# A graph layer's edge lists: one wide copy and a fused scale-and-add for each pack, and the upper source one-hot moved to ScalarE in two passes

## The chip, the cores and the metric

One core of a Trainium2 chip. The metric is the device time of one execution in microseconds (us), which is that of this core.

## The reference

A graph layer with residual and layer norm over N = 12,500 nodes of 128 features and E = 412,500 edges that are sorted by `dst`:

```python
x_i = x[src] * edge_weight[:, None]
x_j = x[dst]
h = relu(concat([x_i, x_j], 1) @ W1 + b1)
messages = h @ W2 + b2
out = zeros_like(x).at[dst].add(messages)
return layernorm(x + out)
```

## The kernel before

The product with W1 is taken out of the edges: a table A = x @ W1[0:128] and a table B = x @ W1[128:256] + b1 are made first, in DRAM. What is left for an edge is z = w * A[src] + B[dst], the ReLU, and a sum by `dst`. W2 is applied to sums of a window of nodes, not to edges.

The edges go two ways.

- **Blocks.** 280 blocks of 1024 edges. The row of A for each edge is fetched by GpSimd with indirect DMAs (L825, eight for a block, `rows`, a ring of eight blocks). B is spread by TensorE with one-hots that ScalarE makes (L935, L940; matmul L1592). VectorE makes z with eight fused multiply-adds (L1160, `z_ready`), ScalarE takes the ReLU (L957, `hid_ready`), TensorE sums with one-hots (L1602, `sum_edges`), ScalarE copies the sum out (L947, L950, `sum_out`), TensorE applies W2 (L1610, L1611, `messages`), VectorE adds to `sumT` (L1170).
- **Lists.** 33 lists of 3840 edges, without indirect DMA. A list is first placed: VectorE finds for each edge its kind (a pair of 128-node chunks of A; 50 kinds) and its rank within the kind (L1290 to L1309, `find_digits` and `find_places`, in 8 slices of 4 tiles), and TensorE puts its words into a slot (L1619, L1623, L1638). In the next body the slots are consumed in 13 **packs** of 4 kinds (the last has 2). For a pack, TensorE gathers rows of A by matmul with one-hots over 256 nodes (two chunks, three bf16 parts, 24 matmuls, L1669, into PSUM bank 4, `a_ps`), and rows of B (12 matmuls, L1683, into bank 5, `b_ps`). Both banks have one buffer. z is made from them in `slot_hid` (a ring of three), the ReLU is taken (L997), and TensorE adds the pack to the list's sum (L1692, `scatter_slots`). The A table is streamed from DRAM for each list (L634, 768 KB a pack, a ring of three), and the slots' node numbers are broadcast to all partitions (L626).

A body of the main loop is 8 **steps**; in step i each engine does block s = 8k + i, slice i of the list that is being placed, and the packs of the list before. Each engine's order is written out by hand, and all waits are on semaphores. Step 0 has no pack; step 1 starts the first two; steps 2 to 5 have two packs each; step 6 has three; step 7 has the last ones. At the turn of a body the finished list is read out, and VectorE prepares the next one (L1256 to L1282). TensorE's order in a step: ranks, `messages(s-1)`, B of block s+1 (L1592), first pack, `sum_edges(s)`, the other packs, placing. ScalarE's: `copy_sums(s-1)`, ReLU of block s, two passes for block s+2, the packs. VectorE's: digits, one-hots of block s+2 (L1149), z of block s, `add_sums(s-1)`, `find_places`, the packs. Ahead of the change a pack is, on ScalarE and VectorE:

```python
def weigh(k, q):                       # ScalarE, L982
    for j in range(pack_kinds(q)):
        last = nc.scalar.activation(slot_hid[:, q % 3, j, :], a_ps[:, j, :], ACT.Copy, scale=slot_w[...])
def spread_kinds(k, q):                # VectorE, L1322: two one-hots over the source, 128 nodes each
    for c in range(GROUP_CHUNKS):
        last = nc.vector.tensor_scalar(a_spread[:, q % 2, c, 0:n], slot_row[...], lane[:, c:c + 1], None, ALU.is_equal)
def add_slots(k, q):                   # VectorE, L1340
    nc.vector.tensor_tensor(slot_hid[...], slot_hid[...], b_ps[:, 0:n, :], ALU.add)
```

## Time and profile before

| | us |
|---|---|
| median of 3 runs (4118.38 to 4128.63) | 4118.64 |
| the profiled execution | 4117.14 |
| its span, first to last instruction | 4115.3 |
| TensorE busy | 3052.5 (74%) |
| VectorE busy | 2531.2 (62%) |
| ScalarE busy | 2178.0 (53%) |
| GpSimd busy | 2144.8 (52%) |
| mean granted TensorE clock | 0.826 of full |

The 1.8 us between span and profiled execution is start and end. No engine is busy all the time, so the busy shares don't name the bound. It has to be read from who waits for whom within a step. Engines in the profile: PE is TensorE, PEld its weight loads, DVE VectorE, ACT ScalarE, POOL GpSimd, SP SyncE.

### The profile page before, as it was taken

The numbers are of one execution on the slowest core, as the hardware profiler recorded it, in microseconds if no ns is written. First come the engines' busy times: TensorE is split into PE (matmuls) and PEld (weight loads), VectorE is DVE, ScalarE is ACT, GpSimd is POOL, SyncE is SP. The second block draws the span as 40 slices with busy tenths as digits, with TensorE's granted clock in tenths as the row PEclk, the third lists the DMA queues.
The fourth block names the chain that finished last, engine by engine and source line by source line (L and its number), as shares of the span: only waits on it lengthen the run. The fifth ranks groups of instructions, "written<-read, shape, count | busy, mean of one in ns | idle before, by whom it ended". The sixth has DMA issues, their size and how long they took to land. (4 is left out here: it accounts for less than half of the span.)

```text
span 4115.3 us, 107058 instructions
## 1 busy us (share of the span) xinstructions
PE 3052.5 (74%) x34321; PEld 2867.8 (70%) x34321; DVE 2531.2 (62%) x7095; ACT 2178.0 (53%) x5496; POOL 2144.8 (52%) x2288
## 2 busy tenths in 40 slices
PE   6557877777777777777777777777777777777874
PEld 5446777677777777777777767767777777776773
DVE  3666566666666665666666666656666666666545
ACT  4545555555555555555555555555555555555556
POOL 4545555555555555555555555555555555555540
PEclk8658888888888888888888888888888888888885
DMA  8666666666666666666666666666666666666644
GB/s 257 188 180 187 177 172 185 181 177 176 168 172 168 173 169 173 175 179 186 172 177 171 172 174 174 168 169 179 181 174 181 186 172 175 177 173 172 180 128 125
DMA packets 941475, 722.41 MB, mean 176 GB/s; under 512 B 205674, under 2 KB 902248, under 8 KB 940961
## 3 DMA queue, kind: packets, MB, share of 16 engines
q1 hardware_dynamic: 867898, 563.59, 49.5%
q0 software_dynamic: 71680, 146.94, 13.1%
q8 instruction: 332, 5.44, 0.6%
q10 hardware_dynamic: 1383, 4.95, 0.3%
q14 instruction: 182, 1.49, 0.1%
HBM read 676.15 MB, written 39.00 MB: 174 GB/s over the span
## 5 line engine op out<-in xcount | busy, mean ns | idle before, releaser
L825 POOL DMA_INDIRECT rows<-A_tab,src_now x2240 | 2127.2, 950 | 1793.2 <-DMA src_now<-col_src 742.1
L1669 PE MATMUL bank<-spare,arrays 128*128 128x128 bf16 x9900 | 765.3, 245 | 710.5 <-ACT spare L989 695.9
L1669 PEld LDWEIGHTS bank<-spare,arrays 128*128 128x128 bf16 x9900 | 693.1, 111 | 763.8 <-issue 628.2
L1602 PE MATMUL bank<-arrays 128*128 128x64 f32 x4480 | 663.8, 311 | 1.5 <-issue 1.0
L1602 PEld LDWEIGHTS bank<-arrays 128*128 128x128 f32 x4480 | 635.7, 226 | 15.9 <-issue 13.4
L957 ACT ACTIVATE arrays<-arrays 128x1024 f32<-128x1024 f32 x280 | 295.8, 1056 | 637.9 <-DVE arrays L1160 624.1
L980 ACT ACTIVATE arrays<-arrays 128x512 bf16<-128x512 bf16 (+1 forms) x429 | 263.0, 613 | 664.6 <-issue 638.0
L1160 DVE SCALAR_TENSOR_TENSOR arrays<-rows,meta_now,bank 128x128 f32<-128x128 f32 x2240 | 601.1, 342 | 3.7 <-PE bank L1592 3.7
L1345 DVE TENSOR_TENSOR spare<-spare,bank 128x512 f32<-128x512 f32 (+1 forms) x429 | 286.2, 667 | 444.7 <-ACT spare L989 440.2
L1692 PE MATMUL bank<-spare 128*128 128x128 f32 x3300 | 537.5, 315 | 0.0
L1692 PEld LDWEIGHTS bank<-spare 128*128 128x128 f32 x3300 | 480.8, 224 | 0.0
L989 ACT ACTIVATE spare<-bank,spare 128x128 f32<-128x128 f32 x1650 | 464.4, 360 | 26.0 <-PE bank L1669 23.6
L1328 DVE TENSOR_SCALAR arrays<-arrays,lane 128x512 bf16<-128x512 bf16 (+1 forms) x858 | 273.2, 363 | 293.8 <-PE bank L1669 289.0
L1683 PE MATMUL bank<-spare,arrays 128*128 128x128 bf16 x4950 | 396.9, 237 | 15.3 <-DVE spare L1345 15.1
L1336 DVE TENSOR_TENSOR spare<-bank,spare 128x512 f32<-128x512 f32 (+1 forms) x429 | 285.2, 665 | 173.7 <-PE bank L1692 173.4
L1683 PEld LDWEIGHTS bank<-spare,arrays 128*128 128x128 bf16 x4950 | 359.9, 108 | 25.5 <-issue 17.5
L1592 PE MATMUL bank<-b_part,spread 64*128 64x128 bf16 x6720 | 281.5, 241 | 36.7 <-DVE arrays L1160 23.1
L975 ACT ACTIVATE arrays<-arrays,lane 128x512 bf16<-128x512 bf16 (+1 forms) x429 | 301.2, 702 | 7.9 <-DMA arrays<-slot_tab 4.8
L1302 DVE TENSOR_TENSOR spare<-arrays,bank 128x1000 bf16<-128x1000 bf16 (+1 forms) x264 | 296.8, 1124 | 0.0
L997 ACT ACTIVATE spare<-spare 128x512 f32<-128x512 f32 (+1 forms) x429 | 267.5, 624 | 38.4 <-DVE spare L1345 38.4
L1592 PEld LDWEIGHTS bank<-b_part,spread 64*128 64x128 bf16 x6720 | 228.1, 107 | 60.0 <-issue 25.8
L1170 DVE TENSOR_TENSOR sumT<-sumT,bank 128x64 f32 x280 | 62.1, 222 | 330.8 <-PE bank L1611 328.4
(156 smaller groups left out, 3410.7 us busy)
## 6 DMA issues: line engine op xcount, KB each, us to landing
spare<-A_tab SPq DMA_DIRECT2D x396, 768.0 KB
arrays<-slot_tab SPq DMA_DIRECT2D x396, 256.0 KB
rows<-A_tab,src_now POOLq DMA_INDIRECT x2240
at_row<-at_tab SPq DMA_DIRECT2D x560, 64.0 KB
b_part<-B_tab SPq DMA_DIRECT2D x560, 48.0 KB
spare<-A_tab SPq DMA_DIRECT2D x66, 192.0 KB
B_tab<-arrays SPq DMA_DIRECT2D x24, 384.0 KB, 2.8
A_tab<-spare SPq DMA_DIRECT2D x24, 384.0 KB, 2.7
```

What stands on the lines that cost most here:

```text
L825: nc.gpsimd.indirect_dma_start(out=rows[:, slot, t, :], out_offset=None, in_=A_tab, in_offset=bass.IndirectOffsetOnAxis(ap=src_now[:, slot ...
L957: nc.scalar.activation(here, here, ACT.Relu).then_inc(hid_ready, 1)
L975: nc.scalar.activation(b_apart[:, 0:n], slot_row[:, q % 4, 1, 0:n], ACT.Square, bias=lane[:, 2:3]).then_inc(b_apart_ready, 1)
L989: last = nc.scalar.activation(slot_hid[:, q % 3, j, :], a_ps[:, j, :], ACT.Copy, scale=slot_w[:, 4 * q + j:4 * q + j + 1])
L1160: last = nc.vector.scalar_tensor_tensor(out=hid[:, slot % 2, t, :], in0=rows[:, slot, t, :], scalar=meta_now[:, slot % RING, 1, t:t + 1], ...
L1302: nc.vector.tensor_tensor(load[:, i % 2, 0:n, :, :], digits[:, i % 2, 0:n, :].unsqueeze(3).broadcast_to((P, n, KINDS, WORDS)), word_ps[:, ...
L1345: nc.vector.tensor_tensor(slot_hid[:, q % 3, 0:n, :], slot_hid[:, q % 3, 0:n, :], b_ps[:, 0:n, :], ALU.add).then_inc(slot_z, 1)
L1592: last = nc.tensor.matmul(pre_ps[:, h * HALF + i, :], spread[half, slot % 2, i, :], b_part[half, slot, part, :], start=(part == 0), stop=( ...
L1602: last = nc.tensor.matmul(win_ps[:, 0:WINDOW], hid[:, slot % 2, t, :], onehot[:, slot, t, :], start=(t == 0), stop=(t == TILES - 1))
L1669: last = nc.tensor.matmul(a_ps[:, j, :], a_spread[:, q % 2, c, j * P:(j + 1) * P], a_pack[:, q % 3, 2 * j + c, part, :], start=(c == 0 and ...
L1683: last = nc.tensor.matmul(b_ps[:, j, :], b_spread[:, q % 2, j * P:(j + 1) * P], b_list[:, part, :], start=(part == 0), stop=(part == 2))
L1692: last = nc.tensor.matmul(list_ps, slot_hid[:, q % 3, j, :], slot_hot[:, q % 2, j, :], start=False, stop=False, skip_group_check=True)
```

## The change

For a pack, three things change, and one more for the placing of a list.

1. ScalarE no longer scales A in four instructions (`weigh`). It copies the B rows out of PSUM in one instruction of 128x512 (`copy_b`), and VectorE makes z with four fused multiply-adds that read A from PSUM (`add_slots`). So PSUM's B bank is free after a copy by ScalarE, and its A bank after VectorE.
2. Of the two one-hots over the source, the upper one (`a_spread[:, :, 1, :]`) is made by ScalarE in two passes, Square(row - node) and then Relu(1 - that), as it makes the B one-hot. `gather_a` has to wait for it (`a_late_ready`).
3. The orders change. TensorE gathers B first, then scatters the earlier pack, then gathers A. ScalarE takes the ReLU of the earlier pack, copies B of the *next* pack, then makes the one-hots. VectorE adds first, then makes the slots' one-hot, then the source one-hot.
4. The digits of all 30 tiles of a list are kept, so that `find_digits` waits for nothing and the ranks of a slice take five matmuls of one width in place of eight.

```diff
-            def weigh(k, q):
-
-                act.wait_ge(a_gathered, k * PACKS - PACKS + q + 1)
-                act.wait_ge(slots_read, k)
+                act.wait_ge(a_apart_ready, k * PACKS - PACKS + q + 1)
+                hold(act, a_gathered, k * PACKS - PACKS + q - 1 if q >= 2 else k * PACKS - PACKS)
+                act.sem_inc(go, 1)
+                nc.scalar.activation(a_spread[:, q % 2, 1, 0:n], a_apart[:, 0:n], ACT.Relu, bias=1.0,
+                                     scale=-1.0).then_inc(a_late_ready, 1)
+
+            def copy_b(k, q):
+
+                act.wait_ge(b_gathered, k * PACKS - PACKS + q + 1)
                 hold(act, list_scattered, k * PACKS - PACKS + q - 2 if q >= 3 else k * PACKS - PACKS)
-                for j in range(pack_kinds(q)):
-                    last = nc.scalar.activation(slot_hid[:, q % 3, j, :], a_ps[:, j, :], ACT.Copy,
-                                                scale=slot_w[:, 4 * q + j:4 * q + j + 1])
-                last.then_inc(weighed, 1)
+                n = pack_kinds(q)
+                nc.scalar.copy(slot_hid[:, q % 3, 0:n, :], b_ps[:, 0:n, :]).then_inc(b_copied, 1)
...
                         for j in pack_steps(i):
+                            if 0 <= j - 1 < PACKS:
+                                hidden_slots(k, j - 1)
+                            if 0 <= j + 1 < PACKS:
+                                copy_b(k, j + 1)
                             if j + 2 < PACKS:
                                 spread_slots(k, j + 2)
-                            if 0 <= j < PACKS:
-                                weigh(k, j)
-                            if 0 <= j - 1 < PACKS:
-                                hidden_slots(k, j - 1)
...
-                for c in range(GROUP_CHUNKS):
-                    last = nc.vector.tensor_scalar(a_spread[:, q % 2, c, 0:n], slot_row[:, q % 4, 0, 0:n],
-                                                   lane[:, c:c + 1], None, ALU.is_equal)
-                last.then_inc(a_spread_ready, 1)
+                nc.vector.tensor_scalar(a_spread[:, q % 2, 0, 0:n], slot_row[:, q % 4, 0, 0:n], lane[:, 0:1], None,
+                                        ALU.is_equal).then_inc(a_spread_ready, 1)
...
-                n = pack_kinds(q)
-                dve.wait_ge(weighed, k * PACKS - PACKS + q + 1)
-                dve.wait_ge(b_gathered, k * PACKS - PACKS + q + 1)
-                nc.vector.tensor_tensor(slot_hid[:, q % 3, 0:n, :], slot_hid[:, q % 3, 0:n, :], b_ps[:, 0:n, :],
-                                        ALU.add).then_inc(slot_z, 1)
+                dve.wait_ge(a_gathered, k * PACKS - PACKS + q + 1)
+                dve.wait_ge(b_copied, k * PACKS - PACKS + q + 1)
+                for j in range(pack_kinds(q)):
+                    here = slot_hid[:, q % 3, j, :]
+                    last = nc.vector.scalar_tensor_tensor(out=here, in0=a_ps[:, j, :], scalar=slot_w[:, 4 * q + j:4 * q + j + 1],
+                                                          in1=here, op0=ALU.mult, op1=ALU.add)
+                last.then_inc(slot_z, 1)
...
             def pack_step(k, j):
                 if 0 <= j + 1 < PACKS:
-                    gather_a(k, j + 1)
+                    gather_b(k, j + 1)
                 if 0 <= j - 1 < PACKS:
                     scatter_slots(k, j - 1)
                 if 0 <= j + 1 < PACKS:
-                    gather_b(k, j + 1)
+                    gather_a(k, j + 1)
```

How the orders move is seen in three places. First ScalarE in a step with two packs, from the second pass of the block's one-hot (L940 before, L943 after) over one pack. Before, `spare` and `arrays` hold the pack's tiles and `bank` is PSUM; L975 and L980 are the two passes of the B one-hot, L989 `weigh`, L997 the pack's ReLU:

```order
L940 ACTIVATE spread,count_all<-apart 128x512 [waits apart_ready,pre_ready]
L975 ACTIVATE arrays<-arrays,lane 128x512 [waits b_spread_ready,row_loaded2]
L980 ACTIVATE arrays<-arrays 128x512 [waits b_gathered,b_apart_ready]
L989 ACTIVATE spare<-bank,spare 128x128 [waits list_scattered,slots_read,a_gathered]
L989 ACTIVATE spare<-bank,spare 128x128 x3
L997 ACTIVATE spare<-spare 128x512 [waits slot_z]
```

and of the change, the same place, one pack (L1005 is the ReLU, L999 `copy_b`, L978 and L981 the two Squares, L986 and L991 the two Relus; behind the step's last pack comes `copy_sums`, L950 and L953):

```order
L1005 ACTIVATE spare<-spare 128x512 [waits slot_z]
L999 COPY spare<-bank 128x512 [waits list_scattered,b_gathered]
L978 ACTIVATE arrays<-arrays,lane 128x512 [waits b_spread_ready,row_loaded3]
L981 ACTIVATE arrays<-arrays,lane 128x512 [waits a_late_ready]
L986 ACTIVATE arrays,spare<-arrays 128x512 [waits list_counted,b_gathered,b_apart_ready]
L991 ACTIVATE arrays<-arrays 128x512 [waits a_apart_ready,a_gathered]
```

The pack's first instruction used to be a one-hot and is now the ReLU; nothing on ScalarE waits for A's rows at its head any more, but `copy_b` waits for B's rows of the pack that comes next. Second, TensorE in such a step, before:

```order
L1592 MATMUL bank<-b_part,spread 128x128 [waits z_ready,block_loaded1,spread_ready]
L1669 MATMUL bank<-spare,arrays 128x128 [waits weighed,pack_loaded2,a_spread_ready]
L1692 MATMUL bank<-spare 128x128 [waits slot_hidden,hot_ready]
L1683 MATMUL bank<-spare,arrays 128x128 [waits slot_z,b_spread_ready]
L1602 MATMUL bank<-arrays 128x64 [waits sum_added,hid_ready,oh_ready]
```

and of the change (L1615 is `messages`, L1597 B of the next block, L1689 `gather_b`, L1698 the scatter, L1675 `gather_a`, L1607 `sum_edges`):

```order
L1615 MATMUL bank<-win_sum,w_sb 128x64 [waits sum_out]
L1597 MATMUL bank<-b_part,spread 128x128 [waits z_ready,block_loaded1,spread_ready]
L1689 MATMUL bank<-spare,arrays 128x128 [waits b_copied,b_spread_ready]
L1698 MATMUL bank<-spare 128x128 [waits slot_hidden,hot_ready]
L1675 MATMUL bank<-spare,arrays 128x128 [waits pack_loaded2,slot_z,a_late_ready,a_spread_ready]
L1607 MATMUL bank<-arrays 128x64 [waits sum_added,hid_ready,oh_ready]
```

`gather_a` moved behind the scatter and waits for VectorE's z in place of ScalarE's `weighed`. Third, VectorE behind `find_places` (its last is L1309 before, L1315 after). Before:

```order
L1309 TENSOR_TENSOR spare<-bank,arrays 128x512 [waits placing]
L1328 TENSOR_SCALAR arrays<-arrays,lane 128x512 [waits a_gathered,row_loaded0]
L1328 TENSOR_SCALAR arrays<-arrays,lane 128x512
L1336 TENSOR_TENSOR spare<-bank,spare 128x512 [waits list_scattered]
L1345 TENSOR_TENSOR spare<-spare,bank 128x512 [waits b_gathered,weighed]
```

and of the change (L1349 the fused multiply-adds, L1339 the slots' one-hot, L1332 the source one-hot):

```order
L1315 TENSOR_TENSOR spare<-bank,spare 128x512 [waits placing]
L1349 SCALAR_TENSOR_TENSOR spare<-bank,spare 128x128 [waits b_copied,a_gathered]
L1349 SCALAR_TENSOR_TENSOR spare<-bank,spare 128x128 x3
L1339 TENSOR_TENSOR spare<-bank,spare 128x512 [waits list_scattered]
L1332 TENSOR_SCALAR arrays<-arrays,lane 128x512 [waits a_gathered,row_loaded0]
```

The z of the pack went from the end of its group to the head, directly behind `find_places`.

## Rows read from the trace of the kernel before

The eight windows of rows 4 run from the start of one block's ReLU (L957) to that of the next: first step 1 of a body, then steps 2 to 7, and last step 0 of the next body.

**Rows 1.** The page, part 1: busy time of each engine.

```profile
PE 3052.5 (74%) x34321; PEld 2867.8 (70%) x34321; DVE 2531.2 (62%) x7095; ACT 2178.0 (53%) x5496; POOL 2144.8 (52%) x2288
```

**Rows 2.** Groups by line: busy us, mean ns | idle before, releasers.

```profile
L825 POOL DMA_INDIRECT rows<-A_tab,src_now x2240 | 2127.2, 950 | 1793.2 <-DMA src_now<-col_src 742.1 <-issue 646.4 <-DVE arrays L1160 400.6
L1669 PE MATMUL bank<-spare,arrays 128*128 128x128 bf16 x9900 | 765.3, 245 | 710.5 <-ACT spare L989 695.9 <-DVE arrays L1328 11.0 <-issue 0.2
...
L989 ACT ACTIVATE spare<-bank,spare 128x128 f32<-128x128 f32 x1650 | 464.4, 360 | 26.0 <-PE bank L1669 23.6 <-issue 2.5
...
L975 ACT ACTIVATE arrays<-arrays,lane 128x512 bf16<-128x512 bf16 (+1 forms) x429 | 301.2, 702 | 7.9 <-DMA arrays<-slot_tab 4.8
...
L1345 DVE TENSOR_TENSOR spare<-spare,bank 128x512 f32<-128x512 f32 (+1 forms) x429 | 286.2, 667 | 444.7 <-ACT spare L989 440.2 <-PE bank L1683 1.1 <-issue 0.6
...
L980 ACT ACTIVATE arrays<-arrays 128x512 bf16<-128x512 bf16 (+1 forms) x429 | 263.0, 613 | 664.6 <-issue 638.0 <-PE bank L1683 19.3
...
L886 ACT COPY rows<-bank 128x512 f32<-128x512 f32 (+1 forms) x25 | 14.5, 579 | 4.7 <-PE bank L1533 3.0
```

**Rows 3.** Line L1656, the first matmuls of a list's turn.

```profile
L1656 PE MATMUL bank<-ident,spare x66: 269/383/422, 286.6 to 3879.7; 128*50 128x128 f32 x66
```

**Rows 4.** Windows of a body: us, PE, PEld, DVE, ACT, POOL busy, PEclk, DMA, GB/s.

```profile
1988.55:1996.10 7.55, 7.24 (x96) 6.83 (x95) 6.67 (x19) 5.52 (x12) 5.26 (x6) 0.88 0.81 202
1996.10:2010.25 14.15, 9.83 (x130) 9.46 (x129) 9.26 (x23) 7.98 (x21) 9.86 (x12) 0.88 0.78 213
2010.25:2026.73 16.48, 12.87 (x148) 12.43 (x146) 9.39 (x23) 8.50 (x23) 9.42 (x10) 0.79 0.72 188
2026.73:2041.87 15.14, 11.51 (x148) 11.13 (x146) 9.31 (x23) 8.50 (x22) 6.66 (x8) 0.89 0.68 183
2041.87:2055.65 13.78, 10.15 (x148) 9.77 (x146) 9.30 (x23) 8.50 (x23) 6.96 (x8) 1.00 0.69 204
2055.65:2075.77 20.12, 14.79 (x190) 14.19 (x188) 11.07 (x27) 10.94 (x30) 12.94 (x14) 0.92 0.45 123
2075.77:2093.11 17.34, 10.88 (x101) 9.57 (x100) 9.44 (x42) 6.87 (x18) 9.47 (x11) 0.79 0.55 156
2093.11:2101.40 8.29, 8.29 (x63) 7.71 (x61) 5.88 (x16) 3.08 (x7) 0.10 (x1) 0.50 0.56 149
```

**Rows 5.** Timeline within two steps: start, us, engine, line [idle before <-releaser].

```profile
2031.86 2.72 PE L1669 MATMUL bank<-spare,arrays 128*128 128x128 bf16 x24 [3.44 <-ACT spare L989]
...
2036.18 1.95 PE L1602 MATMUL bank<-arrays 128*128 128x64 f32 x16
...
2038.33 1.50 PE L1669 MATMUL bank<-spare,arrays 128*128 128x128 bf16 x24 [0.19 <-ACT spare L989]
2038.58 0.23 ACT L947 COPY win_sum<-bank 128x64 f32<-128x64 f32 x1
2038.67 0.38 ACT L950 ACTIVATE fold_count<-fold,count_all 128x64 f32<-128x64 f32 x1
...
2039.69 2.15 DVE L1160 SCALAR_TENSOR_TENSOR arrays<-rows,meta_now,bank 128x128 f32<-128x128 f32 x8
...
2040.61 0.83 PE L1683 MATMUL bank<-spare,arrays 128*128 128x128 bf16 x12
...
2041.87 1.06 ACT L957 ACTIVATE arrays<-arrays 128x1024 f32<-128x1024 f32 x1 [2.83 <-DVE arrays L1160]
...
2042.16 0.42 PE L1610 MATMUL bank<-win_sum,w_sb 128*128 128x64 f32 x2
...
2042.93 0.22 DVE L1170 TENSOR_TENSOR sumT<-sumT,bank 128x64 f32 x1 [1.09 <-PE bank L1611]
2043.07 0.35 DVE L1299 TENSOR_TENSOR spare<-arrays,bank 128x200 f32<-128x200 bf16 x1
...
2045.44 0.61 DVE L1328 TENSOR_SCALAR arrays<-arrays,lane 128x512 bf16<-128x512 bf16 x2
...
2045.74 1.12 ACT L989 ACTIVATE spare<-bank,spare 128x128 f32<-128x128 f32 x4
```

75 lines of the change are left out of this document (39 added, 36 removed).

## The prediction

> **What bounds the kernel now.** I read the engines' busy shares first. None is above 74% [rows 1], so no engine is the bound by its work alone, and the groups have to say who waits. TensorE stands idle for 710.5 us ahead of `gather_a` (L1669), nearly all of it for `weigh` on ScalarE (L989) [rows 2]. VectorE stands idle for 444.7 us ahead of `add_slots` (L1345), for the same line. GpSimd's 1793.2 us idle is no bound: a block is eight fetches of 950 ns with 0.3 us of issue between them (646.4 us over 2020 of them), 10 us, or 80 us for a body.
>
> A body is (3879.7 - 286.6) / 32 = 112.3 us long [rows 3]. The windows [rows 4] split it by step: 7.6 us for step 1, 14.2, 16.5, 15.1 and 13.8 us for the four steps with two packs, 20.1 with three, 17.3 for step 7 and the turn, 8.3 for step 0. At full clock TensorE's work in a two-pack step is 10.2 us (the window with PEclk 1.00, which lasts 13.8), VectorE's 9.3, ScalarE's 8.5. So there are 3 to 6 us in each such step in which the three wait for each other.
>
> The timeline says why [rows 5]. In each two-pack step TensorE waits once for 3.44 us. `gather_a` of the step's first pack may not start before `weigh` has emptied the one A bank, and `weigh` stands behind all that ScalarE does first: it waits for z of the block (the ReLU L957 was held up 2.83 us by VectorE), makes the block's one-hot and then a pack's one-hot. VectorE in turn can't go on to the next block before it has added, behind `weigh`. That is a ring: z of the block, ReLU, one-hots, `weigh`, gather, `weigh`, add, z. After such a wait the granted clock is often at the lower of its two levels (1.2 against 2.4 GHz): the gather behind the 3.44 us wait took 2.72 us, the one behind a 0.19 us wait 1.50 [rows 5]; PEclk of the steps varies from 0.79 to 1.00 [rows 4].
>
> **The change, costed.** Its busy time alone speaks against it. ScalarE per pack: four weighings removed (464.4 / 429 = 1.08 us), added a copy of 128x512 from PSUM (579 ns by L886, the same form), a Square (702) and a Relu (613) [rows 2]: +0.81 us, 350 us in all. VectorE per pack: the add (667 ns) and one of two one-hots (the pair takes 0.61) go, and four multiply-adds come. L1160 has the same form with the PSUM operand on the other side: eight in 2.15 us at 342 ns each, so 0.26 from start to start, and four make 1.12 us [rows 2, 5]: +0.15 us. TensorE: the same columns in fewer matmuls for the ranks, nothing.
>
> The Trainium skill, "ScalarE: Activation LUTs", section "Rules for kernel authors", would leave such work on VectorE: relu, add and multiply go there, since ScalarE is up to three times slower per element. The trace agrees on the price (0.31 us for a one-hot on VectorE, 1.3 in two passes on ScalarE). By that rule the kernel gets 350 us more of ScalarE work, and slower if ScalarE is the bound. It has 8.5 us of work in a step of 15, so here the rule prices a cover, not the time.
>
> What counts is the new ring. I follow it at full clock, with t = 0 at the start of `copy_sums` on ScalarE and 0.1 us (0.14 from ScalarE to TensorE) for each hand-over (estimates from the starts in [rows 5]):
> - `copy_sums` ends at 0.47 (2038.58 to 2038.67 + 0.38); `messages` at 0.61; `add_sums` 0.77 later (2042.16 to 2042.93), at 1.38; `find_places` 0.14 later, at 1.52, for 2.37 us (2043.07 to 2045.44): 3.89.
> - `add_slots` now is the next thing on VectorE: 1.12 us, 5.01. The A bank is free.
> - `gather_a` at 5.13. What else it waits for is there: ScalarE reaches the earlier pack's ReLU at about 2.9, so the scatter runs from 3.6 to 4.6, and the one-hots are a pack old. 1.33 us: 6.47.
> - `sum_edges`, 1.83 us (its sixteen passes, 1.95 to the modelled end): 8.30. `gather_b` of the pack that comes next, 0.83, and hand-over: 9.23.
> - ScalarE's `copy_b`. Instructions in a row overlap by 0.1 (four of 360 ns in 1.12 us: L989), so copy 0.47, two Squares 0.60 each, Relu with its accumulator 0.63, Relu 0.51: 12.04. There the next `copy_sums` stands.
>
> So a two-pack step takes **12.0 us**. The new wait is on ScalarE, some 2.4 us for `gather_b` (its ReLU of pack j is done at 6.8, B comes at 9.2). On TensorE the waits are in pieces: 0.5 us before `messages`, 1 before the scatter, 0.5 before `gather_a`. Its 10 us of work in 12 without one long wait is why I take full clock. Nothing is queued behind the new wait for `a_late_ready`: the Relu for pack j+2 ends six us before its gather. The transfers of packs and rows hang on `gather_a`'s end and come a ring of three ahead, about 16 us by the new pace.
>
> The Trainium skill, same page, section "What ACT_TABLE_LOAD costs", gives 186 ns + 0.833 ns per element, 93 ns more for a bias operand, and 93 ns of overlap: by its figures the chain of five is 0.52 + 2 x 0.61 + 0.52 + 0.52, and the step the same within 0.1.
>
> The rest of the body, each by the same durations. Step 1 has no z of packs, but two sets of one-hots on ScalarE (2.5 us for the block, then 2.34, a wait and copy to 5.8, 2.34, 0.4): 8.5 in place of 7.6, a loss of 0.9. Step 6: the third pack adds to ScalarE its ReLU 0.52, the copy and the (half as wide) passes, 2.65: 14.7 for 20.1. It leaves TensorE 0.55 us behind. Step 7: `find_places` is short (2 tiles, I take 1.4), the gather is 12 matmuls, and the rest is `sum_edges` and two scatters: placed by 8.8, and 6.65 us of turn as now (list copied, next one prepared, z), so 15.1 for 17.3, with the 0.55 15.6. Step 0 stays.
>
> Sum: 2.1 + 9.3 + 5.4 + 1.7 - 0.9 = 17.6 us of 112.9. I take 17.0, since step 1 begins with a clock of 0.5 to 0.88 which I counted as full. 33 lists x 17.0 = 561 us. 4117.1 - 561 = 3556; the median lies 1.5 above the profiled execution: **3558 us**. Own range of this case 3470 to 3660: 0.9 us more or less in each of the steps.
>
> **Rivals.**
> - *The transfers bind.* Steps 1 to 6 hold the loads of packs. Share times length of steps 2 to 6 is 11.0 + 11.9 + 10.3 + 9.5 + 9.1 = 52 us of full engines [rows 4]; in 12.0 x 4 + 14.7 = 63 us that is 82%. The highest window now is 0.81, at 202 GB/s. If they don't get above 0.72 when every engine also asks, these steps take 72 us, 9 more: +300 us, 3850. For it: nothing ran so dense for so long. Against it: no wait for a pack is in the groups now. Chance 0.15. A mixture with the clock (a third of each step at the lower level, +3 us a body, 100 us) lies between.
> - *Little comes of it.* ScalarE's five passes are a third longer in a row than I take (each pass waits for the one before it, or the Squares don't overlap), and the clock stays as now. Then +0.8 for the passes and +1.2 for clock in a step, body 102 to 106: 3780 to 3920. Chance 0.12.
> - *Slower.* The ring now has `messages`, `gather_a`, `sum_edges` and `gather_b` in series. At the lower clock these cost more: 1.2 for the gather (2.72 against 1.50), 1.7 and 0.6 for the other two in proportion, 0.5 for `messages`: 16.0 us a step, where the mean now is 14.9; with about 4 more in step 6 and 3 in step 7 the body is 8 us over today's: 4380. It decides from about two thirds of the time at the lower level on. Against it is that the long waits go. Chance 0.04.
> - *It doesn't do what it says*: the A bank is free no earlier, since VectorE comes to `add_slots` as late as ScalarE to `weigh`. `find_places` now ends 3.57 us after `messages` starts, and `weigh` began at 2045.74, 3.58 after it. Then only the add's 1.12 for the weighing's 1.12 is exchanged, and what gains is the second gather of a step. Within 0.3%: chance 0.02. Against it: the second pack's `weigh` and its wait are gone from the ring whatever the first does.
>
> **How the numbers follow.** 0.67 for the forecast, 0.15, 0.12, 0.04 and 0.02. The low end is that of the forecast, 3460; the high end goes into the transfers' case, 3790, where about 0.1 is left above and 0.07 below. Faster by over 0.3% (12 us, about what can be told from no change here) in all but the last two: 0.94; same 0.02, slower 0.04.
>
> **What would show it.** In the profile after: two-pack steps of 12.0 us from ReLU to ReLU; `gather_a`'s idle falls from 710 us to under 150, released by VectorE; ScalarE idle before `copy_b` about 2.4 us a step, by TensorE; ScalarE busy 2178 + 350 = 2530 us, VectorE near 2570 to 2590; PEclk in steps 2 to 6 at 0.95 or more; DMA share near 0.75. Wrong, if TensorE waits for a pack's DMA, if PEclk stays near 0.83, or if GpSimd's 80 us a body shows as VectorE's wait for `rows`.

## The result and the profile after

The changed kernel takes 3674.9 us (median of 4 runs, 3656.8 to 3681.6), the kernel before 4123.6 (4 runs): a ratio of 0.890, with a 95% interval of 0.887 to 0.894. That is 449 us less. The prediction said 3558 and 561 us less, so the direction held and a fifth of the gain is missing. The time lies 15 us above the range of 3470 to 3660 us that the prediction gave its own case, and inside its whole range (3460 to 3790) only because that reaches into the case of the transfers, which did not happen.

The page of the kernel after, parts 1 and 2, and the groups that answer to [rows 2] (busy us, mean ns | idle before, what ended it; L1675 is `gather_a`, L999 `copy_b`, L1349 `add_slots`, L1698 the scatter, L978 and L981 the Squares, L986 and L991 the Relus):

```profile
PE 2998.3 (81%) x33694; PEld 2750.3 (75%) x33694; DVE 2539.2 (69%) x7887; ACT 2374.4 (65%) x5133; POOL 2145.1 (58%) x2289
...
L1675 PE MATMUL bank<-spare,arrays 128*128 128x128 bf16 x9900 | 670.0, 228 | 121.8 <-DVE spare L1349 121.8
...
L1349 DVE SCALAR_TENSOR_TENSOR spare<-bank,spare 128x128 f32<-128x128 f32 x1650 | 464.4, 344 | 307.5 <-PE bank L1675 295.3
L1698 PE MATMUL bank<-spare 128*128 128x128 f32 x3300 | 498.6, 299 | 181.4 <-ACT spare L1005 176.8
...
L999 ACT COPY spare<-bank 128x512 f32<-128x512 f32 (+1 forms) x429 | 240.2, 560 | 466.4 <-PE bank L1689 441.3
...
L981 ACT ACTIVATE arrays<-arrays,lane 128x512 bf16<-128x512 bf16 (+1 forms) x429 | 297.2, 693 | 0.0
...
L986 ACT ACTIVATE arrays<-arrays 128x512 bf16<-128x512 bf16 (+1 forms) x429 | 257.4, 600 | 0.0
```

TensorE's idle time ahead of `gather_a` fell from 710.5 to 121.8 us, and what ends it is VectorE. In its place ScalarE waits 441 us for B (`copy_b` for `gather_b`, L1689) and TensorE 177 us ahead of the scatter. ScalarE's busy time rose by 196 us, less than the 350 forecast, VectorE's by 8.

The timeline of one two-pack step, from `copy_sums` to `copy_sums` (start, us, engine, line, what):

```profile
1903.06 0.20 ACT L950 COPY win_sum<-bank 128x64 f32<-128x64 f32 x1
...
1903.56 0.43 PE L1615 MATMUL bank<-win_sum,w_sb 128*128 128x64 f32 x2 [0.24 <-ACT fold_count L953]
...
1904.35 0.22 DVE L1178 TENSOR_TENSOR sumT<-sumT,bank 128x64 f32 x1 [1.69 <-PE bank L1616]
1904.48 0.36 DVE L1305 TENSOR_TENSOR spare<-spare,bank 128x200 f32<-128x200 bf16 x1
...
1906.65 1.13 PE L1698 MATMUL bank<-spare 128*128 128x128 f32 x8 [0.87 <-ACT spare L1005]
1906.86 1.12 DVE L1349 SCALAR_TENSOR_TENSOR spare<-bank,spare 128x128 f32<-128x128 f32 x4
...
1908.12 1.50 PE L1675 MATMUL bank<-spare,arrays 128*128 128x128 bf16 x24 [0.34 <-DVE spare L1349]
...
1909.46 1.95 PE L1607 MATMUL bank<-arrays 128*128 128x64 f32 x16
...
1911.24 0.85 PE L1689 MATMUL bank<-spare,arrays 128*128 128x128 bf16 x12
...
1912.13 0.59 ACT L999 COPY spare<-bank 128x512 f32<-128x512 f32 x1 [2.27 <-PE bank L1689]
...
1914.46 0.62 ACT L991 ACTIVATE arrays<-arrays 128x512 bf16<-128x512 bf16 x1
...
1914.98 0.19 ACT L950 COPY win_sum<-bank 128x64 f32<-128x64 f32 x1
```

These are the members of the predicted ring in its order (`find_places` begins at L1305), and from 1903.06 to 1914.98 it takes 11.92 us against 12.04 in the sum. Each member starts within 0.2 us of its time in the sum: the scatter at 3.59 (3.6), z of the pack at 3.80 (3.89), `gather_a` at 5.06 (5.13), `gather_b` at 8.18 (8.30), the copy at 9.07 (9.23). The waits are where they were said to be (2.27 us on ScalarE for B, three short ones on TensorE).

Windows of three such steps, of step 7 with most of the turn (the step ends at 1973.71), and of steps 0 and 1 (the columns are those of [rows 4]):

```profile
1903.40:1939.18 35.78, 31.44 (x423) 29.13 (x423) 28.12 (x81) 28.35 (x61) 21.95 (x24) 1.00 0.90 239
1954.99:1973.10 18.11, 13.13 (x94) 11.43 (x93) 9.27 (x45) 5.49 (x13) 12.63 (x14) 0.61 0.57 162
```

```profile
1973.71:1980.89 7.18, 7.18 (x54) 6.57 (x53) 5.88 (x16) 2.91 (x6) 0.00 (x0) 0.50 0.61 165
1980.89:1989.65 8.76, 7.02 (x88) 6.30 (x87) 6.02 (x17) 7.94 (x18) 6.10 (x7) 0.88 0.64 173
```

In steps 3 to 5 the granted clock is full (1.00) and the transfers' share is 0.90 without anyone waiting for them. In step 7 the clock is 0.61. [Rows 4] had 0.79 there.

These windows are of one body, and the bodies differ in the steps outside 3 to 6. A step 1 and a step 7 of other bodies of the same run:

```profile
1881.41:1891.46 10.05, 10.05 (x87) 9.64 (x87) 6.15 (x17) 7.93 (x17) 7.54 (x8) 0.53 0.72 186
...
2053.17:2068.69 15.52, 9.46 (x96) 8.03 (x95) 9.96 (x47) 5.49 (x14) 11.86 (x13) 0.88 0.64 182
```

I went through 29 bodies of this run (the fourth to the 32nd), and in each of these steps the length goes with the granted clock. Step 1 takes 8.75 us in ten bodies (clock 0.87 to 1.00), 9.2 in two, and 10.0 to 11.0 in the other seventeen (0.50 to 0.54). Step 2 takes 11.9 to 12.2 us in eighteen (1.00) and 13.5 to 14.4 in eleven (0.76 to 0.87). Step 7 takes 15.2 to 15.5 us in four (0.88 to 0.89) and 18.1 to 18.9 in twenty-five (0.61 to 0.72).

Since the two kernels have the same eight steps in a body, I took the mean time from one block's ReLU to the next, by step, over the bodies of each run. The steps are means over 31 bodies, from the fourth on. The body is the mean over the first 29 of these, since the last two have a shorter turn or none, so the eight don't add up to it exactly. The table holds also the experiments that follow (us):

| kernel | body | 0 | 1 | 2 | 3 | 4 | 5 | 6 | 7 |
|---|---|---|---|---|---|---|---|---|---|
| before | 112.2 | 8.0 | 7.4 | 14.2 | 15.8 | 15.0 | 14.7 | 19.8 | 16.9 |
| predicted | 95.3 | 8.3 | 8.5 | 12.0 | 12.0 | 12.0 | 12.0 | 14.7 | 15.6 |
| the change | 99.2 | 7.2 | 9.7 | 12.6 | 12.0 | 11.9 | 11.9 | 15.8 | 17.6 |
| e1: one-hots on VectorE | 97.8 | 6.4 | 9.0 | 11.9 | 11.6 | 11.4 | 11.4 | 15.9 | 19.4 |
| e2: B ahead of the sum | 101.4 | 8.4 | 9.9 | 14.0 | 12.4 | 11.4 | 11.4 | 16.0 | 17.1 |
| e3: both fills | 98.2 | 7.6 | 9.5 | 13.6 | 12.1 | 11.9 | 11.9 | 15.8 | 15.1 |
| e4: old TensorE order | 145.5 | 8.3 | 12.0 | 18.5 | 19.4 | 20.6 | 20.2 | 26.7 | 18.8 |
| e6: z of a pack first | 91.5 | 6.9 | 9.4 | 9.5 | 11.4 | 11.4 | 11.4 | 15.3 | 15.9 |
| e7: e6 and e1 | 94.1 | 6.5 | 8.9 | 10.3 | 11.0 | 11.0 | 11.0 | 15.5 | 19.4 |
| e8: e7 and fill | 91.7 | 6.1 | 8.8 | 10.1 | 11.0 | 11.0 | 11.0 | 15.5 | 17.7 |
| e9: order alone | 122.9 | 6.4 | 8.1 | 16.2 | 16.2 | 16.4 | 16.9 | 22.0 | 19.9 |
| e10: e6 and ReLU early | 84.2 | 6.2 | 10.1 | 10.0 | 10.4 | 10.4 | 10.5 | 13.7 | 12.8 |
| e11: fill in step 7 | 95.7 | 6.6 | 9.6 | 12.5 | 11.9 | 11.9 | 11.9 | 15.8 | 15.0 |
| e12: old digits | 98.8 | 6.2 | 10.6 | 12.3 | 11.9 | 11.9 | 11.9 | 15.8 | 17.7 |
| e13: e10 and e1 | 83.5 | 6.1 | 9.5 | 10.0 | 9.8 | 10.0 | 10.5 | 13.9 | 13.4 |

### The profile page after: what moved, and what is told of

It is laid out like the page before. It is cut to its first block, busy times and chain, and to the rows that moved or that the text cites. A ratio compares the mean times of both kernels' runs of the same rounds, so it can differ in the third digit from the quotient of the medians.

```text
span 3679.7 us, 107093 instructions
## 1 busy us (share of the span) xinstructions
PE 2998.3 (81%) x33694; PEld 2750.3 (75%) x33694; DVE 2539.2 (69%) x7887; ACT 2374.4 (65%) x5133; POOL 2145.1 (58%) x2289
## 3 DMA queue, kind: packets, MB, share of 16 engines
q0 software_dynamic: 71680, 146.94, 14.6%
## 4 chain that ended last, share of the span: by engine, by line
PE 45%; issue 18%; DVE 17%; ACT 13%; DMA 3%; DVEq 2%; SPq 1%; ACTq 1%; POOL 0%; POOLq 0%
PE bank L1607 15%; PE bank L1675 11%; DVE spare L1349 5%; PE bank L1698 4%; PE bank L1689 4%; DVE arrays L1168 4%; ACT arrays L978 3%; ACT arrays L981 2%; PE bank L1615 2%; PE bank L1597 2%; DVE spare L1313 2%; DVE spare L1305 2%; PE bank L1616 2%; ACT apart L938 1%; PE bank L1643 1%
## 5 line engine op out<-in xcount | busy, mean ns | idle before, releaser
L1675 PE MATMUL bank<-spare,arrays 128*128 128x128 bf16 x9900 | 670.0, 228 | 121.8 <-DVE spare L1349 121.8
L1675 PEld LDWEIGHTS bank<-spare,arrays 128*128 128x128 bf16 x9900 | 620.6, 102 | 151.1 <-issue 147.2
L1607 PE MATMUL bank<-arrays 128*128 128x64 f32 x4480 | 723.8, 330 | 0.9 <-DVE sumT L1178 0.5
L1607 PEld LDWEIGHTS bank<-arrays 128*128 128x128 f32 x4480 | 692.8, 244 | 16.2 <-issue 15.4
L1349 DVE SCALAR_TENSOR_TENSOR spare<-bank,spare 128x128 f32<-128x128 f32 x1650 | 464.4, 344 | 307.5 <-PE bank L1675 295.3
L1698 PE MATMUL bank<-spare 128*128 128x128 f32 x3300 | 498.6, 299 | 181.4 <-ACT spare L1005 176.8
L1698 PEld LDWEIGHTS bank<-spare 128*128 128x128 f32 x3300 | 438.6, 208 | 210.6 <-issue 206.8
L999 ACT COPY spare<-bank 128x512 f32<-128x512 f32 (+1 forms) x429 | 240.2, 560 | 466.4 <-PE bank L1689 441.3
L1689 PE MATMUL bank<-spare,arrays 128*128 128x128 bf16 x4950 | 373.4, 226 | 23.7 <-ACT arrays L986 23.2
L1689 PEld LDWEIGHTS bank<-spare,arrays 128*128 128x128 bf16 x4950 | 318.4, 103 | 51.6 <-issue 16.5
L1597 PE MATMUL bank<-b_part,spread 64*128 64x128 bf16 x6720 | 281.5, 241 | 37.7 <-DVE arrays L1168 23.4
L978 ACT ACTIVATE arrays<-arrays,lane 128x512 bf16<-128x512 bf16 (+1 forms) x429 | 302.6, 705 | 4.3 <-DMA arrays<-slot_tab 4.3
L1005 ACT ACTIVATE spare<-spare 128x512 f32<-128x512 f32 (+1 forms) x429 | 257.6, 600 | 73.8 <-DVE spare L1349 71.7
L981 ACT ACTIVATE arrays<-arrays,lane 128x512 bf16<-128x512 bf16 (+1 forms) x429 | 297.2, 693 | 0.0
L1308 DVE TENSOR_TENSOR spare<-spare,bank 128x1000 bf16<-128x1000 bf16 (+1 forms) x264 | 296.7, 1124 | 0.1
L1339 DVE TENSOR_TENSOR spare<-bank,spare 128x512 f32<-128x512 f32 (+1 forms) x429 | 283.4, 661 | 0.0
L1597 PEld LDWEIGHTS bank<-b_part,spread 64*128 64x128 bf16 x6720 | 228.3, 106 | 62.3 <-issue 27.0
L986 ACT ACTIVATE arrays<-arrays 128x512 bf16<-128x512 bf16 (+1 forms) x429 | 257.4, 600 | 0.0
```

The costliest lines, as they stand in the source:

```text
L978: nc.scalar.activation(b_apart[:, 0:n], slot_row[:, q % 4, 1, 0:n], ACT.Square, bias=lane[:, 2:3]).then_inc(b_apart_ready, 1)
L981: nc.scalar.activation(a_apart[:, 0:n], slot_row[:, q % 4, 0, 0:n], ACT.Square, bias=lane[:, 3:4]).then_inc(a_apart_ready, 1)
L1308: nc.vector.tensor_tensor(load[:, i % 2, 0:n, :, :], digits[:, i * SLICE:i * SLICE + n, :].unsqueeze(3).broadcast_to((P, n, KINDS, WORDS)) ...
L1349: last = nc.vector.scalar_tensor_tensor(out=here, in0=a_ps[:, j, :], scalar=slot_w[:, 4 * q + j:4 * q + j + 1], in1=here, op0=ALU.mult, op ...
L1597: last = nc.tensor.matmul(pre_ps[:, h * HALF + i, :], spread[half, slot % 2, i, :], b_part[half, slot, part, :], start=(part == 0), stop=( ...
L1607: last = nc.tensor.matmul(win_ps[:, 0:WINDOW], hid[:, slot % 2, t, :], onehot[:, slot, t, :], start=(t == 0), stop=(t == TILES - 1))
```

## The experiments

Each is compared with the kernel before on its own chip, at 4121 to 4122 us; the change, at 0.890, has 3675. Theory of the ring: the gain is that a two-pack step is now the ring of the prediction, and everything in it counts while nothing beside it does.

**e1, the one-hot back on VectorE.** Both instructions of `spread_kinds` again, and ScalarE's Square and Relu for the upper half gone.

```diff
-                nc.vector.tensor_scalar(a_spread[:, q % 2, 0, 0:n], slot_row[:, q % 4, 0, 0:n], lane[:, 0:1], None,
-                                        ALU.is_equal).then_inc(a_spread_ready, 1)
+                for c in range(GROUP_CHUNKS):
+                    last = nc.vector.tensor_scalar(a_spread[:, q % 2, c, 0:n], slot_row[:, q % 4, 0, 0:n],
+                                                   lane[:, c:c + 1], None, ALU.is_equal)
+                last.then_inc(a_spread_ready, 1)
...
-                pe.wait_ge(a_late_ready, k * PACKS - PACKS + q + 1)
```

> The change, but both source one-hots are made by VectorE again (two instructions of 0.31 us), and ScalarE's Square and Relu for the upper one are gone. Theory (the two-pack step is the ring copy_sums, messages, add_sums, find_places, add_slots, gather_a, sum_edges, gather_b, copy_b, passes): the Square and the Relu of the last pack are members of the ring, 1.1 us. So the step falls from 11.9 to 10.8 us, step 6 by 1.9, step 1 by about 1; 7.4 us of a body, 3430 us in all. VectorE's 0.6 us more lie in its waits. Rival (ScalarE's two passes are what relieves VectorE, so this part of the change earns its share): the step stays at 11.9 or grows by 0.3 to 0.6, 3680 to 3750 us.

Measured: 3623.1 us, ratio 0.878 (0.876 to 0.881), 52 us less than the change. The rival is out: this part of the change, taken alone, costs time. But the step fell only to 11.4, not to 10.8, and step 7 grew to 19.4. So there is a second bound at 11.45, and step 7 has a cause of its own. That cause is a wait of VectorE in the turn which the change does not have; it is shown behind the last experiment. The placing ends as late as in the change (11.4 us into step 7), and what follows it takes 8.6 us in place of 6.5.

**e2, B of the second pack ahead of `sum_edges`.**

```diff
                     for j in stepped[:1]:
                         pack_step(k, j)
+                    for j in stepped[1:2]:
+                        first_b(k, j)
                     sum_edges(s, i % RING)
```

> The change, but in each step TensorE gathers B of the step's second pack ahead of sum_edges, not behind it. Nothing else moves. Theory of the ring: sum_edges (1.83 us) leaves the ring, which would be 10.1 us; then TensorE's own work (10.5 busy in the window after) comes next, so the step is 10.5 to 10.8 us, about 7 us of a body, 3440 us. Rival (the transfers bind: DMA share in these steps is 0.75 to 1.03 now): the step stays above 11.5 us, and TensorE or VectorE waits for DMAs; 3640 us or more.

Measured: 3739.9 us, ratio 0.907 (0.906 to 0.909), 65 us more than the change. The theory's 3440 us is missed; the rival's "3640 us or more" holds as a number but not for its reason, since steps 4 and 5 fell, to 11.4 again. Two windows of such steps:

```profile
1852.27:1863.71 11.44, 10.23 (x143) 9.70 (x142) 9.44 (x27) 9.57 (x20) 7.12 (x8) 1.00 0.79 215
1863.71:1875.16 11.45, 10.24 (x143) 9.70 (x142) 9.38 (x27) 9.57 (x20) 6.21 (x7) 1.00 1.03 284
```

The steps are equally long with the transfers' share at 0.79 and at 1.03, and TensorE has more than 1 us idle: neither is the bound. The 11.45 us are a second ring, found in this run's timeline: `gather_a` of one step's second pack (1868.67), B, sum, scatter, the next `gather_a`, placing, ranks, `messages` (1875.63), then on VectorE `add_sums`, `find_places`, `add_slots`, and `gather_a` at 1880.12. I add it up from its pieces: 1.34 + 0.69 + 1.78 + 0.95 + 1.34 + 0.43 + 0.43 + 0.71 + 0.14 + 2.38 + 1.26 = 11.45. The same waits stand in the change, so the ring should be there too, half a microsecond shorter than the first. What e2 lost, it lost in steps 0 and 2 (1.2 and 1.4 us). The granted clock of step 2 is 0.75 to 0.93 in every body of this run, where the change has 1.00 in eighteen of 29. Why the lower level reaches into step 2 so often here is open.

**e3, idle matmuls in step 7 and at the turn.** They only keep TensorE busy; nothing reads what they write.

```diff
             def turn_slots(k):
 
+                hold(pe, slot_z, k * PACKS - PACKS)
+                for _ in range(40):
+                    nc.tensor.matmul(a_ps[:, 3, :], ones_bf[:, :], upto[:, :], start=True, stop=True)
...
                 hold(pe, b_copied, k * PACKS - PACKS + q)
+                if q == PACKS - 1:
+                    for _ in range(30):
+                        nc.tensor.matmul(b_ps[:, 3, :], ones_bf[:, :], upto[:, :], start=True, stop=True)
```

> The change, with matmuls that nothing reads: 30 of 128x128 ahead of gather_b of the last pack in step 7, where TensorE waits 1.85 us, and 40 at the turn of a body, where it waits 3 to 4 us. Theory (the 112 us missing against my sum are the clock at its lower level in step 7, step 0 and step 1, where sum_edges takes 3.6 us for 1.8 and twelve scatter passes 2.9 for 1.4): the clock stays up, step 7 falls from 18.1 by about 3.5 us, step 0 and 1 together by 2: 5.5 us of a body, 3495 us. Rival (these steps are long by their chain on VectorE and ScalarE): no gain, or 1 to 2 us a body lost to the added matmuls, 3675 to 3740 us.

Measured: 3639.7 us, ratio 0.882 (0.880 to 0.885), 35 us less, which is neither expectation. Step 7 fell by 2.5 us (3.5 expected), steps 0 and 2 grew by 1.4 together, where steps 0 and 1 should have fallen by 2. In one body the matmuls at the turn began after a wait of 2.3 us and took 3.64 us, at the lower level, ahead of work that was ready; in the others they took 2.4 to 4.0. They were in the way; e11 leaves them out.

**e4, TensorE's old order.**

```diff
             def pack_step(k, j):
                 if 0 <= j + 1 < PACKS:
-                    gather_b(k, j + 1)
+                    gather_a(k, j + 1)
                 if 0 <= j - 1 < PACKS:
                     scatter_slots(k, j - 1)
                 if 0 <= j + 1 < PACKS:
-                    gather_a(k, j + 1)
+                    gather_b(k, j + 1)
```

> The change, but TensorE's order in a pack is the old one: gather_a, scatter, gather_b. The instructions are the same. Theory: copy_b of the next pack then waits for gather_a and the scatter, twice in a step: followed member by member the step is 16.5 us, the body about 27 us longer, 4450 to 4600 us, slower than the kernel before. Rival (the gain comes from the exchange of instructions, four weighings for one copy, whatever the order): 3650 to 3850 us.

Measured: 5204 us, ratio 1.263 (1.260 to 1.265). The sign is the theory's and the size is larger: 18.5 to 20.6 us a two-pack step, not 16.5. The waits of this run, longest first (engine, line waited for, us, times, longest):

```profile
ACT spare L999 <- PE bank L1689: 2071.7, 427, 7.8
...
DVE sumT L1178 <- PE bank L1616: 1164.6, 262, 7.7
DVE spare L1349 <- ACT spare L999: 1115.5, 231, 5.9
...
PE bank L1675 <- DVE spare L1349: 532.1, 193, 3.1
```

ScalarE waits for B at every pack, VectorE for ScalarE's copy, TensorE for VectorE. My sum left out that z of the second pack now waits for the copy. That this is the whole difference was not tested.

**e6, z of the first pack ahead of `add_sums` and `find_places`.** It takes `find_places` off both rings.

```diff
                     pre_hidden(s, i)
+                    ahead = list(pack_steps(i))[:1] if consumes else []
+                    for j in ahead:
+                        if 0 <= j < PACKS:
+                            add_slots(k, j)
                     if not (isinstance(s, int) and s == 0):
                         add_sums(s - 1)
...
                             if 0 <= j < PACKS:
-                                add_slots(k, j)
+                                if j not in ahead:
+                                    add_slots(k, j)
```

> The change, but VectorE makes z of a step's first pack directly behind z of the block, ahead of add_sums and find_places. Theory after the first four runs: there are two rings, the one of the prediction (11.9 us) and a second (11.45 us) that runs gather_a, gather_b, sum_edges, scatter, gather_a, placing, ranks, messages, then add_sums, find_places and add_slots. Both go through find_places, and this edit takes them both off it. What is left goes from sum_edges over ScalarE's passes, copy_sums, the block's ReLU and one-hot and the pack's ReLU to the scatter and gather_a: 11.4 us. So the two-pack step is 11.4 to 11.5, the time 3590 to 3630 us. Rival (the two-pack step of 11.45 in the last two runs is TensorE's own work or the transfers, not a ring over VectorE): 11.4 to 11.5 here too, so this run alone does not tell; the next does.

Measured: 3442.3 us, ratio 0.836 (0.833 to 0.839), 233 us less than the change. The steps are at 11.42, where the expectation put the third ring at 11.4. It can be followed in this run's timeline: the pack's ReLU (1880.40), the scatter (1881.16), `gather_a` (1882.13), `sum_edges` (1883.47), `gather_b` (1885.25), the copy (1886.14), behind the passes `copy_sums` (1888.99), the block's ReLU (1889.33) and one-hot, and the pack's ReLU again at 1891.83, 11.43 us after the first. The time came out 150 us below the expected one because of two steps that I had left out: step 2 fell by 3.1 us, to 9.5 (its first pack has no scatter to wait for), and step 7 by 1.7, since the clock stays up in 19 of its 29 bodies.

**e7, e6 with both one-hots on VectorE.**

> The run before and both source one-hots on VectorE. Theory (two rings, both cut now): 10.3 us by the ring over ScalarE, about TensorE's busy time of 10.5, so a two-pack step of 10.4 to 10.8 us and 3440 to 3500 us in all. Rival (TensorE's work or the transfers hold the step at 11.45): the step stays at 11.4 or more, and the time at 3600 us or more.

Measured: 3510.9 us, ratio 0.852 (0.850 to 0.854), 69 us more than e6. Not 10.4 but 11.0 us a step. The timeline shows one more ring, over all three engines: z of the block, its ReLU and one-hot, the pack's ReLU, the scatter, `gather_a`, VectorE's second z, the slots' one-hot, both source one-hots, digits, the next z. I did not add it up or cut it. In steps 3 to 5 this edit gains, 0.4 us each as it gained 0.4 to 0.5 in e1. The loss is in step 2 (0.8 us) and above all in step 7 (3.5 us). There the placing ends 2.0 us later than in e6, with the clock at the lower level more often, and behind it VectorE has the wait that e1 has. So the opposite signs of e1 and e7 don't come from the ring of the dense steps.

**e8, e7 with the fill in step 7.**

> The run before and 30 matmuls of 128x128 that nothing reads, ahead of gather_b of the last pack in step 7 and not at the turn. Theory (step 7 is long by the lower clock behind the wait for its scatter): sum_edges there takes 1.95 us in place of 3.6 and the twelve scatter passes 1.6 in place of 2.9; step 7 falls by 2.5 to 3.5 us; 80 to 110 us less than the run before. Rival (the lower level is only put off into steps 0 to 2): half of it or less comes back, 0 to 50 us.

Measured: 3432.3 us, ratio 0.833 (0.831 to 0.835), 79 us less than e7, just under the theory's 80 to 110 and clear of the rival's 0 to 50. `sum_edges` takes 1.95 us in every body and the placing ends 3.1 us earlier, as the theory has it. Step 7 fell by 1.7 us only, since VectorE's wait behind the placing is now there in every body.

**e9, the kernel before with TensorE's new order and nothing else.** The diff is that of e4 the other way.

> The kernel before, with nothing of the change but TensorE's order in a pack: gather_b, scatter, gather_a. Theory: gather_b now needs the add, which stands behind weigh, and gather_a comes 1.6 us and more later in both packs of a step, so the step grows by 3 to 5 us: 4600 to 4900 us. So neither half of the change gains alone. Rival (the order is what gains): 3700 to 4000 us.

Measured: 4449 us, ratio 1.079 (1.076 to 1.082). That is slower, as the theory said, and less so than its 4600 to 4900 us: the two-pack steps grew by 0.4 to 2.2 us, not by 3 to 5, and 3.0 of the body's 10.7 us are in step 7. There VectorE starts to read the placed list 3.5 us later than in the kernel before, for no wait that the profile shows; this is not explained. So TensorE's order alone loses 8%, the rest of the change with TensorE's old order loses 26%, and together they gain 11%. The new orders of ScalarE and VectorE were not undone by themselves, so what they are worth is not known.

**e10, e6 with the earlier pack's ReLU ahead of the block's.**

```diff
+                    ahead = list(pack_steps(i))[:1] if consumes else []
+                    for j in ahead:
+                        if 0 <= j - 1 < PACKS:
+                            hidden_slots(k, j - 1)
                     hidden(s, i)
...
-                            if 0 <= j - 1 < PACKS:
+                            if 0 <= j - 1 < PACKS and j not in ahead:
                                 hidden_slots(k, j - 1)
```

> The run with add_slots of the first pack ahead (3442 us), and ScalarE takes the ReLU of the earlier pack, for a step's first pack, ahead of the block's ReLU and one-hot, not behind them. Theory: the 11.42 us of that run are the ring sum_edges, gather_b, copy, passes, copy_sums, block's ReLU, block's one-hot, pack's ReLU, scatter, gather_a; the edit takes the block's ReLU and one-hot (2.5 us) off it, so TensorE's own work is next, 10.3 to 10.5 us a step. In step 7 the scatter no longer waits 1.85 us, so the clock should stay up and step 7 fall by 1 to 3 us: 5 to 8 us of a body, 3200 to 3290 us. Rival (TensorE's work with the transfers holds the step near 11.4, or the lower clock only moves): 3380 us or more.

Measured: 3201.8 us, ratio 0.776 (0.774 to 0.778), 473 us less than the change. Two dense steps, and step 7:

```profile
1836.81:1847.18 10.37, 10.14 (x143) 9.67 (x143) 9.75 (x29) 9.45 (x21) 7.83 (x9) 1.00 1.00 287
1847.18:1857.55 10.37, 10.13 (x143) 9.66 (x143) 9.45 (x27) 9.45 (x21) 7.73 (x9) 1.00 0.90 242
...
1882.09:1895.63 13.54, 10.50 (x105) 9.08 (x103) 9.83 (x47) 4.97 (x12) 10.18 (x12) 0.85 0.61 167
```

TensorE is busy for 10.14 of 10.37 us, so its own work looks like the bound, as the theory had it. e13 shows that it is not quite: with the same matmuls two of its three dense steps are shorter. Step 7 fell from 15.9 to 12.8 with no idle matmul in it: the placing ends 6.4 us into it in most bodies, `sum_edges` takes 1.95 us in all of them, and the mean clock of the step is 0.87 where the change has 0.73.

**e11, the idle matmuls in step 7 alone.**

> The change, with the 30 idle matmuls of 128x128 in step 7 alone (not at the turn). Theory (the lower level in step 7 is what made it 17.6 us where the sum gave 15.6): sum_edges 1.95 and the last scatters 1.6 us, step 7 at 14.5 to 15.3 as in the run with both fills, steps 0 to 2 as in the change; 3585 to 3610 us. Rival (the lower level is put off to steps 1 and 2, as the run with both fills hints): step 7 falls as much, but half of it or more comes back, 3625 to 3660 us.

Measured: 3566.1 us, ratio 0.865 (0.862 to 0.868), 109 us less than the change, which does nothing but add 990 matmuls. The time is 20 us under the expected range, and the rival is out: step 7 fell to 15.0 us and nothing came back in steps 0 to 2 (step 0 fell by 0.6). Step 7 on TensorE in the change, and in e11 (L1607 is `sum_edges`, L1698 and L1701 the scatter):

```profile
1958.25 1.31 PE L1698 MATMUL bank<-spare 128*128 128x128 f32 x8 [1.85 <-ACT spare L1005]
1959.36 1.49 PE L1675 MATMUL bank<-spare,arrays 128*128 128x128 bf16 x12
1960.64 3.62 PE L1607 MATMUL bank<-arrays 128*128 128x64 f32 x16
1964.05 2.88 PE L1698 MATMUL bank<-spare 128*128 128x128 f32 x12
```

```profile
1810.73 1.85 PE L1689 MATMUL bank<-upto,ones_bf 128*128 128x128 bf16 x30
...
1814.07 0.83 PE L1675 MATMUL bank<-spare,arrays 128*128 128x128 bf16 x12
1814.74 1.95 PE L1607 MATMUL bank<-arrays 128*128 128x64 f32 x16
1816.52 1.56 PE L1701 MATMUL bank<-spare 128*128 128x128 f32 x12
```

With the wait of 1.85 us filled, the same three groups take 4.3 us in place of 8.0. The placing then ends 8.46 us into the step in every body, where the change has 11.4 in the mean.

**e12, the digits as before.** The ring of two slices, the waits of `find_digits`, and eight matmuls for the ranks.

```diff
+                hold(dve, before_ready, k * SLICES + i - 1)
+                hold(dve, loaded, k * SLICES + i - 1)
-                nc.vector.tensor_tensor(digits[:, i * SLICE:i * SLICE + n, :], kind_ps
+                nc.vector.tensor_tensor(digits[:, i % 2, 0:n, :], kind_ps
...
-                    add(after, 0, at - SLICE)
+                    shifted((i - 1) % 2, slice_tiles(i - 1), after, False, False)
```

> The change without its fourth part: digits in a ring of two slices, find_digits with its waits, eight matmuls for the ranks. Theory (prediction: nothing): 3660 to 3690 us, the same as the change. Rival (the waits of find_digits are on the second ring, or the five matmuls of one width are shorter on TensorE): 10 to 40 us slower.

Measured: 3670.5 us, ratio 0.891 (0.888 to 0.894), the same as the change's 0.890. In sum the fourth part of the change is worth nothing that can be measured. But the sum hides two shifts of 2.5 us and more in step 7. With the old digits the clock stays up in 25 of 29 bodies (in four in the change), so the placing ends 2.5 us earlier, at 8.9; and VectorE's wait in the turn is there, in 26 bodies, so what follows takes 9.3 us in place of 6.5. That they cancel is luck.

**e13, e10 with both one-hots on VectorE.**

> The fastest run so far (3202 us: add_slots of the first pack and its predecessor's ReLU ahead) with both source one-hots on VectorE again. It asks what the second part of the change, the one-hot on ScalarE, is worth once the rings are cut. Theory (TensorE's own 10.3 us of work hold the two-pack step, ScalarE and VectorE have slack of about 1 us): 10.4 us a step, 3190 to 3230 us, no difference. Rival (VectorE with 0.6 us more in each step, 10 us of work, becomes the bound): 10.6 to 11.0 us a step, 3240 to 3330 us.

Measured: 3181.8 us, ratio 0.774 (0.770 to 0.778), not to be told from e10's 0.774 to 0.778. In the whole time it makes no difference that can be measured where the upper one-hot is made. The reason given was wrong, though: steps 3 and 4 did not stay at 10.4 but fell to 9.8 and 10.0, step 5 stayed, and step 7 took 0.6 back. A window of step 3:

```profile
984.18:993.93 9.75, 9.63 (x140) 9.49 (x141) 9.72 (x30) 7.52 (x16) 7.55 (x8) 1.00 0.92 257
```

VectorE is busy for 9.72 of 9.75 us and TensorE for 9.63, with no fewer matmuls to do than in e10. So e10's 10.37 us was not the floor of TensorE's work, and here two engines are at theirs together.

**A wait of VectorE at the turn, in e1, e7, e8 and e12.** These four runs have it and the change, e6, e10 and e11 have not; of the runs with both one-hots on VectorE, e13 has it in two bodies only. It stands within the instructions that prepare the next list. In e1 (start, us, idle before):

```profile
862.52 0.18 DVE L1268 CAST bank<-spare 128x30 f32<-128x30 bf16 x1
865.76 0.19 DVE L1270 TENSOR_TENSOR spare<-spare 128x30 f32<-128x30 f32 x1 [3.06 <-issue]
```

and summed over e1, e8 and e12 (us, times, longest):

```profile
DVE spare L1270 <- issue: 53.0, 19, 3.7
```

```profile
DVE spare L1270 <- issue: 93.8, 29, 3.7
```

```profile
DVE spare L1281 <- issue: 73.9, 26, 3.4
```

The profile shows no semaphore that ends it. In the trace's transfers an 8 KB packet on the queue for instructions, q14, begins 2.0 to 2.1 us before VectorE goes on, in all 17 waits of over 1 us in e1 and in e7, in all 29 of e8 and in 25 of the 26 of e12. So VectorE most likely waits for its own next instructions. What decides where in a body that falls no run tested. It is worth about 2.0 us a body in e1, an estimate of 66 us over 33 bodies: without it e1 would have gained more than twice its 52 us.

## Why the prediction was right, and where it was short

- **What bounds the kernel: right.** No engine but the order of waits. e10 shows it from the other side: with the same instructions, and two groups of each step moved, the time is 473 us less.
- **The ring and its 12.0 us a step: right.** Steps 3 to 5 measure 11.9 to 12.0, and the members start within 0.2 us of the sum. The clock stays full in them, as argued from the missing long wait. Step 2 is at 12.6, since the clock is lower in eleven of its 29 bodies. All four together were to gain 11.4 us a body and gained 11.3.
- **The change's parts.** The exchange of four weighings for one copy, with the fused add and the new orders, carries the gain; neither TensorE's order alone (e9) nor the rest without it (e4) has it. The prediction costed the one-hot on ScalarE as covered by idle time, but by its own list the Square and the Relu are members of the ring. I had both sentences and did not put them together: e1 shows that this part costs 52 us in the change. The digits were costed at nothing, and e12 agrees in the sum, by two shifts that cancel.
- **Where it failed: the steps outside 2 to 5.** Step 7 was put at 15.6 and is 17.6, step 6 at 14.7 and is 15.8, step 1 at 8.5 and is 9.7; step 0 gave 1.1 back. The forecast took 17.0 of the sum's 17.6 us, a body of 95.9. Measured is 99.2, and 3.3 x 33 = 109 us of the 117 that are missing.
  - *Step 7.* The term is "the rest is `sum_edges` and two scatters: placed by 8.8", which is 8.46 us after the block's ReLU (`copy_sums` starts 0.34 before it). I took it at full clock, and at full clock it is right to a hundredth: 8.46 in the four bodies in which the clock stays up. In the others TensorE's clock goes to the lower level behind the wait of 1.85 us ahead of the first scatter, the same work takes 3.7 us longer, and the placing ends at 11.7 or later. The turn behind it was put at 6.65 us and takes 6.5. e11 gets 109 us back by filling that wait and nothing else, so the cause is shown. What is open is when the wait has this effect. It is as long in the four bodies where the clock stays up, and in the 25 of e12.
  - *Step 6.* ScalarE is done with it when the sum says, 14.6 us in (14.7). Then it waits 1.25 us for z of the next block. VectorE makes that behind z of the third pack, for which it had to wait 2.77 us for `gather_a`. The sum for this step followed ScalarE and left that path out. All of step 7 up to the first scatter shifts with it, which lengthens TensorE's wait there.
  - *Step 1.* At full clock it takes 8.75 us, 0.25 over the sum; at the lower level 10.0 and more, with TensorE busy all the time (10.05 of 10.05 in the window shown). The lower clock was foreseen there, in the 0.6 us taken off the sum, and cost 0.9 in the mean. This is read from one run's bodies; no experiment changed the clock in step 1 alone.
  - *The starting point.* The sum began from one body of 112.9 us, and their mean is 112.2. And "0.9 us more or less in each of the steps" does not give 3470 to 3660, which is 3 us a body; 0.9 in eight steps would be 7.
- **The second ring was missed.** It cost the prediction nothing, being 0.5 us shorter, but it is why the dense steps of e1 and e2 stopped at 11.4.
- **The rivals.** *The transfers bind* is out: their share is 0.90 over three steps of the change, and up to 1.00 in e10, with steps of the same length. *Slower* and *little comes of it* did not happen in steps 3 to 5. In step 7 the mechanism of *slower* did: the lower clock on a chain of matmuls in series.
- **What would show it.** `gather_a`'s idle was said to be under 150 and is 122 us; ScalarE's wait for B about 2.4, and is 2.3 us; PEclk in steps 2 to 6 at least 0.95, and is 1.00 in steps 3 to 6, but 0.93 in step 2. The transfers' share was said to be near 0.75 and is 0.80 to 0.89 in the two-pack steps. VectorE's busy time was put at 2570 to 2590 us and is 2539. ScalarE's was put too high by 155 us: the prediction added means of single instructions, which overlap by 0.1 us in a row. Of the signs of being wrong, TensorE waits for no pack's transfer and VectorE not for `rows`. But the clock over the whole run did stay near 0.83 (0.845, and 0.826 before), since steps 7, 0 and 1 spend much of their time at the lower level.
